# Chosen weights turned by DMA in some chunks, and a re-ordered preparation, in a cross-attention and feed-forward kernel

### What is the reference?

```python
def autocorrelation(q, k, v):                      # q = layernorm(x), k = v = ctx, 8 heads
    corr = ifft(fft(q, L) * conj(fft(k, L))).real
    w, idx = top_k(corr, 12)                       # along the 512 lags, for each channel
    w = softmax(w)
    out = sum(w[i] * v[min(idx[i] + pos, L - 1)] for i in range(12))
    return out

x = x + autocorrelation(layernorm(x), ctx, ctx)
h = layernorm(x)
x = x + h @ W.T + bias + sum_e coeffs[e] * scales[e] * (h @ A[e].T) @ Bf[e].T
```

### What was edited?

In the windows that hold the product chunks 0, 1 and 2 of a batch (and that still have an attention chunk to turn: 3 windows in each of six batches and 2 in the seventh, 20 of 64), `w_row` is turned into `w_lag` by two DMA transposes of 128 x 1024 instead of 16 TensorE transposes and two ScalarE copies. Beside this, for the first four row blocks ScalarE writes a float32 copy of `row_hi` to the PSUM banks `f_ps`, and VectorE's subtraction that gives `row_lo` reads this copy; at the start the first blocks of x are loaded ahead of ctx and the fold matrices; the store of x1 and the load of the attention rows are issued ahead of the stores of turned weights; the low part of the last weight tile is made one window later; and the last output group is stored in four pieces, each once its quarter is added. The diff, without the declarations of the semaphores `w_dma` and `hi_copied`:

```diff
@@
             return (b, i) if 0 <= b < BATCH else None
+        def turned_by_dma(n):
+
+            at = product_window(n)
+            return n < N and at is not None and at[1] < 3
+
+        def dma_turns(n):
+
+            return sum(turned_by_dma(i) for i in range(n))
+
         def finished_group(w):
@@
                 sp.wait_ge(out_moved, n + 1)
                 sp.dma_start(parts_of(parts, n), so[:, :, :]).then_inc(parts_out, 16)
+
+            def turn_weights(n):
+
+                at_least(sp, w0_mm, 2 * n)
+                for part, written in enumerate((scaled, w_low)):
+                    sp.wait_ge(written, SUB * (n + 1))
+                    sp.dma_start_transpose(w_lag[:, part, :, :], w_row[:, part, :, :].rearrange("p g l -> p (g l)")
+                                           ).then_inc(w_dma, 16)
@@
             def store_group(g):
                 b, cols = g // 4, slice(g % 4 * WC, (g % 4 + 1) * WC)
+                if g == 4 * BATCH - 1:
+                    for t in range(TB):
+                        sp.wait_ge(y_added, TB * g + t + 1)
+                        sp.dma_start(out[b, t * T:(t + 1) * T, cols], x1p[:, t, :]).then_inc(out_out, 16)
+                    return
                 sp.wait_ge(y_added, TB * (g + 1))
@@
                 sp.dma_start(dst, x_rows[k * T:(k + 1) * T, :]).then_inc(px_in[k], 16)
-            shared.load_v(sp, 0)
-            shared.load_fold(sp)
             load_first_rows(0, rows[0][:, :])
             load_first_rows(1, rows[1][:, :])
+            shared.load_v(sp, 0)
             load_first_rows(2, w_sb[:, 0, :])
             load_first_rows(3, w_sb[:, 1, :])
             shared.load_x(sp, 0)
+            shared.load_fold(sp)
             shared.load_matrices(sp)
@@
                     for q in range(2):
                         load_h(at[0] + 1, q)
+                if r is not None:
+                    store_x1(w, r)
+                    if r % TB < TB - 1:
+                        load_attn(r + 1, True)
                 if made:
                     store_high(2 * w - 4)
                     turn_low(2 * w - 4)
                     load_tile(2 * w - 4 + PW)
                     turn_high(2 * w - 3)
                     store_low(2 * w - 4)
-                if r is not None:
-                    store_x1(w, r)
-                    if r % TB < TB - 1:
-                        load_attn(r + 1, True)
                 if w == LAG - 1:
@@
                 if at and at[1] == 7:
                     load_h(at[0] + 1, 2)
+                if turned_by_dma(w):
+                    turn_weights(w)
                 if made:
                     store_high(2 * w - 3)
+                if 1 < w <= PREPARED:
                     turn_low(2 * w - 3)
                     load_tile(2 * w - 3 + PW)
                     store_low(2 * w - 3)
+                if w == PREPARED + 2:
+                    turn_low(OT - 1)
+                    store_low(OT - 1)
                 if PREPARED + 1 <= w < PREPARED + 1 + TB:
@@
                 if at and at[1] == 7:
                     load_h(at[0] + 1, 3)
-            sp.wait_ge(out_out, 16 * 4 * BATCH)
+            sp.wait_ge(out_out, 16 * (4 * BATCH - 1 + TB))
@@
             def upper_lags(n):
-                pe.wait_ge(w_moved, 2 * (n + 1))
+                if turned_by_dma(n):
+                    pe.wait_ge(w_dma, 32 * dma_turns(n + 1))
+                else:
+                    pe.wait_ge(w_moved, 2 * (n + 1 - dma_turns(n + 1)))
                 lags(0, 1, w1_mm)
@@
                     output(w - 1)
                 fill(w, at, 6)
-                if w < N:
+                if w < N and not turned_by_dma(w):
                     turn_weights(w)
@@
                 at_least(act, w0_mm, 2 * n)
                 for part in range(2):
-                    act.wait_ge(w_turned, 2 * n + part + 1)
+                    act.wait_ge(w_turned, 2 * (n - dma_turns(n)) + part + 1)
                     copy(w_lag[:, part, :, :].rearrange("p i c -> p (i c)"),
@@
             def scale(n):
-                at_least(act, w_turned, 2 * n)
+                at_least(act, w_turned, 2 * (n - dma_turns(n)))
+                at_least(act, w_dma, 32 * dma_turns(n))
                 for g in range(SUB):
@@
                 at_least(act, h_out, 32 * r)
                 copy(row_hi[:, :], rows[w % 2][:, :]).then_inc(hi_done, 1)
+                if r < TB:
+                    act.wait_ge(hi_done, r + 1)
+                    at_least(act, lo_done, r)
+                    copy(f_ps[:, :, :].rearrange("p a c -> p (a c)"), row_hi[:, :]).then_inc(hi_copied, 1)
@@
                 if 1 <= w <= N:
                     copy_output(w - 1)
-                if w < N:
+                if w < N and not turned_by_dma(w):
                     move_lags(w)
@@
                 if r is not None:
                     add_row(w, r)
+                if w == PREPARED + 2:
+                    tile_low(OT - 1)
                 if 1 < w <= PREPARED + 1:
                     tile_low(2 * w - 4)
                 fold_queries(w + 2)
                 fold_values(w + 2)
-                if 1 < w <= PREPARED + 1:
+                if 1 < w <= PREPARED:
                     tile_low(2 * w - 3)
@@
                 dve.wait_ge(hi_done, r + 1)
                 at_least(dve, h_out, 32 * r)
-                nc.vector.tensor_tensor(row_lo[:, :], rows[w % 2][:, :], row_hi[:, :], ALU.subtract).then_inc(lo_done, 1)
+                high = row_hi[:, :]
+                if r < TB:
+                    dve.wait_ge(hi_copied, r + 1)
+                    high = f_ps[:, :, :].rearrange("p a c -> p (a c)")
+                nc.vector.tensor_tensor(row_lo[:, :], rows[w % 2][:, :], high, ALU.subtract).then_inc(lo_done, 1)
```

More of the change, by code:

```diff
@@ L335, in flow @@
         w_moved = sem("a_w_moved")
+        w_dma = sem("a_w_dma")
         w1_mm = sem("a_w1_mm")
@@ L398, in flow @@
         hi_done = sem("f_hi_done")
+        hi_copied = sem("f_hi_copied")
         lo_done = sem("f_lo_done")
```

### What does the profiler show before the change?

One profiled execution on the slowest core, in us unless ns is written; L12 is line 12 of the kernel. 1 busy time (PEld: TensorE's weight loads), 2 busy tenths in 40 slices (PEclk: granted clock), 3 DMA queues, 4 the chain that ended last, 5 costly groups with the idle time before them and its releaser, 6 DMA issues.

```text
span 2786.0 us, 39716 instructions
## 1 busy us (share of the span) xinstructions
PE 2647.7 (95%) x14112; PEld 1706.3 (61%) x14112; DVE 1839.6 (66%) x4710; ACT 1097.0 (39%) x1873; POOL 2165.1 (78%) x1558
## 2 busy tenths in 40 slices
PE   5999855899999999999999999999999999999998
PEld 4666644566666666666666666666666666664443
DVE  5888889766776677666776677667766577644200
ACT  4777734533343343433444344443433244211000
POOL 5899988777897799877897799877897789645222
PEclk8999978899999999999999999999999999999999
DMA  8499985845676566945776476845775476548953
GB/s 311 113 267 263 247 233 130 239 145 203 234 235 207 192 225 224 262 138 189 248 236 211 174 245 221 248 154 186 249 207 166 168 246 225 165 147 303 293 171 113
DMA packets 444390, 587.30 MB, mean 211 GB/s; under 512 B 216992, under 2 KB 343072, under 8 KB 426528
## 3 DMA queue, kind: packets, MB, share of 16 engines
q1 hardware_dynamic: 444192, 584.76, 66.1%
HBM read 383.35 MB, written 151.00 MB: 192 GB/s over the span
## 4 chain that ended last, share of the span: by engine, by line
PE 79%; POOL 6%; DMA 5%; DVE 5%; SPq 2%; issue 2%; ACT 1%; POOLq 0%; DVEq 0%; ACTq 0%
PE f_ps L781 14%; PE f_ps L785 14%; PE f_ps L783 14%; PE a_ps L710 10%; PE a_ps L668 10%; PE a_ps L746 7%; PE a_ps L761 3%; PE a_ps L762 3%; PE a_ps L723 2%; DVE f_rowlo L1308 2%; POOL p_lo L1135 1%; DMA p_hi_t<-p_hi 1%; SPq L516 1%; DMA out_dram<-f_x1p 1%; DMA x_scratch<-a_rows 1%
## 5 line engine op out<-in xcount | busy, mean ns | idle before, releaser
L781 PE MATMUL f_ps<-f_whi,f_hhi 128*128 128x512 f16 x2048 | 776.9, 379 | 3.9 <-DMA f_hlo<-h_scratch 2.4
L785 PE MATMUL f_ps<-f_whi,f_hlo 128*128 128x512 f16 x2048 | 776.9, 379 | 0.0
L783 PE MATMUL f_ps<-f_wlo,f_hhi 128*128 128x512 f16 x2048 | 776.7, 379 | 0.0
L865 ACT ACTIVATE a_side<-a_ps 128x256 f32<-128x256 f32 (+1 forms) x192 | 87.1, 454 | 961.4 <-PE a_ps L746 726.9
L710 PE MATMUL a_ps<-a_w_lag,lags 128*128 128x256 f16 x3072 | 356.2, 273 | 1.3 <-DVE a_tf L1167 1.3
L785 PEld LDWEIGHTS f_ps<-f_whi,f_hlo 128*128 128x128 f16 x2048 | 200.5, 98 | 242.1 <-issue 0.8
L783 PEld LDWEIGHTS f_ps<-f_wlo,f_hhi 128*128 128x128 f16 x2048 | 200.5, 98 | 224.8 <-issue 0.8
L710 PEld LDWEIGHTS a_ps<-a_w_lag,lags 128*128 128x128 f16 x3072 | 300.2, 98 | 60.2 <-issue 4.6
L781 PEld LDWEIGHTS f_ps<-f_whi,f_hhi 128*128 128x128 f16 x2048 | 200.5, 98 | 212.5 <-issue 5.0
L1042 POOL TENSOR_TENSOR a_prod<-a_prod,a_tf 128x512 f32<-128x512 f32 x128 | 160.5, 1275 | 215.5 <-DVE a_tf L1167 215.5
L1042 POOL TENSOR_TENSOR a_zv<-a_zv,a_tw 128x512 f32<-128x512 f32 x128 | 187.1, 1480 | 132.8 <-DVE a_tf L1167 132.7
(11 more groups left out here) (130 smaller groups left out, 5324.8 us busy)
## 6 DMA issues: line engine op xcount, KB each, us to landing
f_whi<-whi_scratch SPq DMA_DIRECT2D x128, 512.0 KB, 5.4
f_wlo<-wlo_scratch SPq DMA_DIRECT2D x128, 512.0 KB, 6.6
a_rows<-in_x_dram SPq DMA_DIRECT2D x62, 1024.0 KB, 8.4
vs<-in_ctx_dram SPq DMA_DIRECT2D x64, 512.0 KB, 7.6
xs<-in_x_dram SPq DMA_DIRECT2D x64, 512.0 KB, 3.6
parts_scratch<-a_so SPq DMA_DIRECT2D x64, 512.0 KB, 4.7
x_scratch<-a_rows SPq DMA_DIRECT2D x32, 1024.0 KB, 5.1
f_x1p<-x_scratch SPq DMA_DIRECT2D x32, 1024.0 KB, 6.2
```

The source lines that it names most:

```text
L781: nc.tensor.matmul(f_ps[:, t, :], h_hi[q][:, kq, rows_t], w_hi[u % WR][:, :, kq, :], start=(k == 0), stop=False)
L783: nc.tensor.matmul(f_ps[:, t, :], h_hi[q][:, kq, rows_t], w_lo[u % WR][:, :, kq, :], start=False, stop=False)
L785: mm = nc.tensor.matmul(f_ps[:, t, :], h_lo[q][:, kq, rows_t], w_hi[u % WR][:, :, kq, :], start=False, stop=(k == DB - 1))
L865: return nc.scalar.activation(out, source, ACT.Copy, **how)
```

### How long did it take before?

| what | value |
|---|---|
| median of 3 runs | 2785.59 us (2785.28 to 2786.66) |
| the profiled execution | 2788.0 us |
| its span | 2786.0 us |
| TensorE matmuls busy, share of the span | 2647.7 us, 95% |
| GpSimd busy | 2165.1 us, 78% |
| VectorE busy | 1839.6 us, 66% |
| ScalarE busy | 1097.0 us, 39% |
| TensorE busy in 300 to 400 us and 400 to 500 us | 67.11 and 55.79 us |
| TensorE busy in 800 to 2600 us | 1799.79 us |
| bytes moved, first fortieth of the span | 311 GB/s |

### What was expected?

TensorE was taken to bound the kernel from window 14, and before that a chain through VectorE, GpSimd and the DMA queue; 17.8 + 28 + 2 + 2 + 2 = 52 us gave 2734 us, range 2721 to 2750 us.

### What happened to the run time?

| | before | changed |
|---|---|---|
| median of 5 runs | 2785.59 us (2783.86 to 2786.9) | 2732.88 us (2730.29 to 2738.97) |
| span of the profiled execution | 2786.0 us | 2730.2 us |
| VectorE busy | 1839.6 us | 1812.5 us |
| ScalarE busy | 1097.0 us | 1065.3 us |

What follows compares the result with a forecast made beforehand.

Steps and rivals of the forecast that it cites:

- The subtraction: Subtraction for row_lo: two 17.60 us waits for an SBUF port fall to about 2.4 us; 28 us of 30.6 counted.
- the step that put them into idle time: First row blocks: the added ScalarE copy of about 2 us fits into idle time.
- The transposes: Twenty windows lose the 16 TensorE transposes, 0.89 us each: 17.8 us saved.
- the DMA transposes land in time: DMA-turned windows: two transposes one after the other stay under 9 us, so no wait of TensorE is expected.
- The two dropped ScalarE copies: DMA-turned windows: the two ScalarE copies that go with the transposes are off the path.
- The start: Start of the kernel: loading x ahead of 0.9 MB at 311 GB/s saves about 2 us.
- The last store in four pieces: End of the kernel: the span ends 4.6 us after the last store leaves; storing a quarter should save 2 us.
- The earlier x1 store and attention load: Window 9: issuing the x1 store and attention load earlier saves perhaps 2 us.

### Why was the prediction right?

The forecast was 2734 us, from a sum of 52 us. The time fell from 2785.59 to 2732.88 us, by 52.7 us. The main cause is VectorE's subtraction that makes row_lo, the float16 low part of a normalised block of rows. It no longer waits 15 us for GpSimd twice, because one of its operands is read from PSUM. With this PSUM copy alone added to the kernel before, the time fell by 32.6 us (ratio 0.9883), and with the copy put in SBUF instead of PSUM the whole change gave only 0.9934 instead of 0.9813. The second cause is the transposes taken off TensorE: in 20 windows of the pipeline the weights are turned by DMA, and each is 0.89 us shorter. In the list below, the time at a window is the time at which VectorE writes its low weights.

- **The subtraction, forecast 28 us.** The step was: twice it took 17.60 us on the chain of waits, because VectorE waited for a port that it shares with GpSimd, and with one operand in PSUM it should take about 2.4 us. It takes 2.27 us. In the kernel with the PSUM copy alone the gain stands at 32.5 us from window 14 on. The mechanism held, and the size was 4.5 us too small. The prediction's own sum of the two stalls was 30.6 us, cut to 28 because GpSimd was near the limit of these windows. GpSimd did become that limit: in the changed kernel it is busy for 35.82 of the 36.13 us between windows 9 and 10, against 46.59 of 53.44 before. But it had more slack than was allowed for, since VectorE's stall had let it run dry as well (it idled for 6.38 us and then, five instructions later, for 6.84 us). The 1.9 us above 30.6 are not told from the scatter, which is 2.7 us at window 9 between three kernels with the same code up to there. The added ScalarE copies took 1.88 us each, and VectorE never waited for them: the step that put them into idle time held. A moved wait that only lets GpSimd pause for 0.15 us gave nearly the same, 30.7 us (ratio 0.989), with both operands in SBUF. This shows that it is GpSimd's unbroken run that keeps VectorE out. The Trainium skill says in "SBUF — State Buffer", Who interferes with whom, that a VectorE instruction with two SBUF inputs contends with a GpSimd instruction that reads SBUF. This case agrees: 2.27 us with one operand from PSUM against 17.60 us with both from SBUF. In the Summary: rules for kernel authors of the Trainium skill's same page it says that the second of the two to issue blocks until the first finishes. Here the measurement goes further: the wait outlasted the running instruction and all that followed it without a gap.
- **The transposes, forecast 17.8 us.** The step was: 20 windows lose 0.89 us of a full TensorE each, and the DMA transposes land in time. Each such window shrank from 38.94 to 38.05 us, alone and in the whole change, and the reader of the turned weights had no idle time ahead of it, with some 5 us to spare. The two dropped ScalarE copies, 1.02 us each, gave nothing more, as was said. The size and the mechanism were both right.
- **The start, forecast 2 us. This step failed.** The step was: x is loaded ahead of 0.9 MB of other input, which at 311 GB/s saves about 2 us (the quotient itself is 2.9 us). Loading the first blocks of x ahead of ctx and the fold matrices did bring the layernorm factors forward, from 23.86 to 22.36 us. But ScalarE works its list in order, and there the spectra of ctx stand ahead of the first normalisation. They now came later, as ctx did, and the normalisation started at 25.27 us instead of 23.90, 1.4 us later and not 2 earlier. The other kernels agree: 25.61 us with the new order of loads (the one with the copy in SBUF), 23.85 to 24.04 us in the three with the old one. At window 0 neither a gain nor the loss can be told from the scatter: 55.39 to 56.66 us in the four kernels with the old order, 55.40 and 56.77 us in the two with the new. ScalarE's timeline of the kernel before, then of the changed kernel:

```profile
21.34 0.62 ACT L865 ACTIVATE a_uk<-a_ps 128x256 f32<-128x256 f32 x2
23.90 2.07 ACT L875 ACTIVATE xs<-xs,stat 128x256 f32<-128x256 f32 x4 [1.94 <-DVE stat L1336]
```

```profile
24.75 0.62 ACT L898 ACTIVATE a_uk<-a_ps 128x256 f32<-128x256 f32 x2
25.27 2.06 ACT L908 ACTIVATE xs<-xs,stat 128x256 f32<-128x256 f32 x4
```

- **The last store in four pieces, forecast 2 us.** From GpSimd's first addition of the last group to the end of the span it is 7.59 us instead of 9.51: 1.9 us. The kernels of the experiments show the same, 7.57 us with the four pieces and 9.5 us without. Right.
- **The earlier x1 store and attention load, forecast 2 us.** Not seen. This term rested on no row. Window 10 came 2 us earlier than with the PSUM copy alone, counted from window 9, and window 11 had lost it again. GpSimd's busy time did the same (35.82 against 37.88 us, then 31.89 against 29.57), as a GpSimd subtraction for the weights now stands later in its list; and GpSimd is busy for 99% of both stretches up to window 10. At window 13 the whole change is 1.1 us ahead of the copy alone, which is no more than the scatter. Whether the earlier store gave anything is left open.

The rest of the profiled 55.8 us is small. Between windows 13 and 14 it is 2.2 us, of which the kernels with one part each show 1.3 us too. TensorE's busy time for the same 188 matmuls there is 34.62 us before, at a mean granted clock of 0.96, and 32.93 us in the changed kernel, at 1.00 (2.4 GHz). But the kernel with the transposes alone gained its 1.3 us at 0.96, so the cause is not shown. Behind window 63 some 1.3 us of waits ahead of the product's matmuls are gone (1.6 us before, 0.3 us in the changed kernel), but two kernels with the same code there as the kernel before had 2.6 and 3.1 us, so this is scatter. So the sum came out right partly by luck: the subtraction gave 4.5 us more than was put down, and this made up for the 4 us of the start and of the earlier x1 store, which are not seen.

### What carries over to other kernels?

An instruction whose maximum is far above its median (17.6 us against 2.4 us here) is worth more study than the groups with the largest sums: look at what the other engine does at its start and at its end. When VectorE reads both operands from SBUF beside a dense GpSimd list, it may have to wait for a gap in that list; here an operand in PSUM took the stall away, at the price of a ScalarE copy of 1.88 us for each block, and a short wait in GpSimd's list at the right place did nearly the same, at the price of 1.9 us of GpSimd's time each time. Ahead of bringing a load forward, look whether each in-order list behind it takes that input first; here ScalarE's did not.

### What did the hardware show beyond that?

- VectorE did not get in at the end of the running GpSimd instruction, but waited through ten further ones, 15.6 us from the start of the subtraction to the end of the gap at 401.1 us. A gap of 0.15 us was enough, and so was this one of 0.08 us. One more GpSimd instruction of 4.04 us in the run made the subtraction 4.0 us longer (21.67 against 17.68 us).
- The one that started first went through. Of the first four subtractions of the kernel before, the second and the fourth were short: after a stall of VectorE, GpSimd had run dry and was waiting for VectorE, so the next subtraction began 0.16 us ahead of GpSimd's next addition (432.28 against 432.44 us), took 2.28 us, and GpSimd's pair of additions took 4.46 us instead of 2.47. The fourth did the same (510.52 against 510.68 us).
- A DMA transpose of a 128 x 1024 float16 tile from SBUF to SBUF took 3.0 to 4.5 us to land (median 3.2) and 1.2 to 2.0 us of SyncE's time to issue in the changed kernel. In the kernel with the DMA transposes alone the longest took 5.7 us to land.
